# Attention with channel mix: output heads normalised in column layout, maxima turned on VectorE, shifts issued by SyncE

## What was changed

The transposes "ot", "oc" and "s" leave TensorE, and with them the tiles o_rows and inv_den. SyncE moves the 16 channel rows of each head from o_cols to o_c (eight transfers a sequence) and the denominators to dens (four); VectorE takes their reciprocal, SyncE moves the inverses to a row a head and spreads each over 16 partitions (three transfers); VectorE multiplies, ScalarE and VectorE split o_c. VectorE turns the maxima in 32x32 blocks, SyncE moves the shifts in four transfers a group, and the extra row of k_stack holds -1. The tables are dealt anew (mix_r of index 0 moves from step 19 to step 0), q and k are stacked apart, and at the start VectorE computes the first rows and the clears are dealt anew.

```diff
     PE_WORK = {
-        1: [("s", 1, 0)],
-        3: [("ot", 0, -1), ("ot", 1, -1)],
-        6: [("s", 2, 0), ("ot", 2, -1), ("ot", 3, -1)],
-        11: [("s", 3, 0), ("oc", 0, -1), ("oc", 1, -1)],
-        14: [("op", 0, -1)],
-        15: [("op", 1, -1)],
-        16: [("s", 0, 1)],
-        17: [("q", 1, 2)],
+        14: [("q", 1, 2)],
+        15: [("op", 0, -1)],
+        17: [("op", 1, -1)],
...
     ACT_WORK = {
...
+        13: [("hi_o", 0, -1), ("hi_o", 1, -1)],
...
     DVE_WORK = {
-        0: [("k", 1, 1), ("mix_r", 1, 1)],
-        1: [("stats", 0, 2), ("stats", 1, 2)],
-        2: [("stats", 2, 2), ("stats", 3, 2)],
-        3: [("moments", 0, 2), ("moments", 1, 2), ("moments", 2, 2), ("moments", 3, 2), ("ln", 0, 2)],
...
-        14: [("q", 0, 2)],
-        15: [("mix_k", 0, 2), ("op", 0, -1)],
-        16: [("op", 1, -1)],
...
-        19: [("k", 0, 2), ("mix_r", 0, 2)],
+        0: [("k", 1, 1), ("mix_r", 0, 1)],
+        1: [("mix_r", 1, 1), ("stats", 0, 2)],
+        2: [("stats", 1, 2), ("stats", 2, 2)],
+        3: [("stats", 3, 2), ("moments", 0, 2), ("moments", 1, 2), ("moments", 2, 2), ("moments", 3, 2), ("ln", 0, 2)],
+        4: [("turned", 2, 0)],
+        6: [("recip", 0, -1)],
+        9: [("turned", 3, 0)],
+        10: [("mult", 0, -1)],
         11: [("wv", 0, 1)],
+        12: [("mult", 1, -1)],
+        13: [("wv", 1, 1), ("lo_o", 0, -1)],
+        14: [("turned", 0, 1), ("lo_o", 1, -1), ("q", 0, 2)],
+        15: [("q", 1, 2)],
+        16: [("mix_k", 0, 2), ("op", 0, -1)],
         17: [("mix_k", 1, 2)],
+        18: [("op", 1, -1)],
+        19: [("turned", 1, 1), ("k", 0, 2)],
...
+            def move_dens(p, g):
+                e, c = g // 2, g % 2
+                sp.wait_ge(o_copied, GROUPS * p + g + 1)
+                wait(sp, inv_rows_in, 16 * p)
+                sp.dma_start(dens[HALF * c + 32 * e:HALF * c + 32 * (e + 1), :], o_cols[DH::32, g, :]).then_inc(den_in, 16)
+
+            def move_heads(p, e):
+                sp.wait_ge(o_copied, GROUPS * p + 2 * e + 2)
+                wait(sp, o_split, CH * p)
+                for quad in range(4):
+                    r = HALF * e + DH * quad
+                    sp.dma_start(o_c[r:r + DH, :, :], o_cols[32 * quad:32 * quad + DH, 2 * e:2 * e + 2, :]).then_inc(o_in, 16)
+
+            def spread_inverses(p):
+                sp.wait_ge(inv_ready, p + 1)
+                wait(sp, o_inv_in, 32 * p)
+                sp.dma_start(inv_rows[:, :], dens[:, :]).then_inc(inv_rows_in, 16)
+                sp.wait_ge(inv_rows_in, 16 * (p + 1))
+                wait(sp, o_scaled, CH * p)
+                for c in range(CH):
+                    sp.dma_start(o_inv[:, c, :], inv_rows[8 * c:8 * c + 8, :].unsqueeze(1).to_broadcast([8, DH, SEQ])
+                                 ).then_inc(o_inv_in, 16)
+
+            def move_shifts(p, g, parity):
+                sp.wait_ge(maxes_turned[g % 2], 2 * p + g // 2 + 1)
+                rows_of = q_stack[parity][SHIFT_ROW::HALF, 2 * g:2 * g + 2, :].bitcast(f32).rearrange(
+                    "u a (t i k) -> u a t i k", t=TILES, i=4)
+                for i in range(4):
+                    sp.dma_start(rows_of[:, :, :, i, :], shifts[32 * i:32 * i + 16, g % 2, :]).then_inc(shift_in[g % 2], 16)
...
             def turn(b, parity):
                 if has(b + 1):
-                    stack(b + 1, 1 - parity)
+                    if early(b + 1, 2):
+                        fill_ones(1 - parity)
+                    stack("q", b + 1, 1 - parity)
+                if has(b - 1):
+                    move_dens(b - 1, 3)
+                    move_heads(b - 1, 1)
+                if has(b + 1):
+                    stack("k", b + 1, 1 - parity)
+                if has(b):
+                    move_shifts(b, 2, parity)
+                if has(b - 1):
+                    spread_inverses(b - 1)
+                if has(b):
+                    move_dens(b, 0)
+                    move_shifts(b, 3, parity)
+                    move_dens(b, 1)
+                    move_heads(b, 0)
+                if has(b + 1):
+                    move_shifts(b + 1, 0, 1 - parity)
+                if has(b):
+                    move_dens(b, 2)
...
+                if has(b + 1):
+                    move_shifts(b + 1, 1, 1 - parity)
...
+                if kind == "hi_o":
+                    if has(p + 2):
+                        act.wait_ge(filled["kf", 1], p + 3)
+                    else:
+                        act.wait_ge(filled["op", 1], p)
+                    act.wait_ge(o_scaled, CH * p + m + 1)
+                    nc.scalar.copy(mix_k[:, 0, m, :], o_c[:, m, :]).then_inc(o_hi, 1)
...
+                if kind == "recip":
+                    dve.wait_ge(den_in, 16 * GROUPS * (p + 1))
+                    nc.vector.reciprocal(dens[:, :], dens[:, :]).then_inc(inv_ready, 1)
+                if kind == "mult":
+                    dve.wait_ge(o_in, 16 * 2 * 4 * (p + 1))
+                    dve.wait_ge(o_inv_in, 32 * (p + 1))
+                    nc.vector.tensor_tensor(o_c[:, m, :], o_c[:, m, :], o_inv[:, m, :], ALU.mult).then_inc(o_scaled, 1)
+                if kind == "lo_o":
+                    dve.wait_ge(o_hi, CH * p + m + 1)
+                    nc.vector.tensor_tensor(mix_k[:, 1, m, :], o_c[:, m, :], mix_k[:, 0, m, :].bitcast(f32),
+                                            ALU.subtract).then_inc(o_split, 1)
+                if kind == "turned":
+                    for u in range(2):
+                        dve.wait_ge(max_drained[u], GS * (GROUPS * p + m + 1))
+                    wait(dve, shift_in[m % 2], 64 * (2 * p + m // 2))
+                    nc.vector.transpose(shifts[:, m % 2, :], maxes[:, m % 2, :]).then_inc(maxes_turned[m % 2], 1)
...
+                if n == 2:         , at the start, while the weights are split
+                    dve.wait_ge(rstd_ready, 1)
+                    for t in range(TILES):
+                        nc.vector.tensor_scalar(rows[:, t, :], x_in[0][:, t, :], neg_mean[:, t:t + 1], rstd[:, t:t + 1],
+                                                ALU.add, ALU.mult).then_inc(rows_ready, 1)
```

More of the change, by code:

```diff
@@ L96, in attention_and_channel_mix @@
         0: [("k", 1, 1)],
-        2: [("s", 1, 0), ("shift", 1, 0), ("v", 0, 1), ("copy", 3, -1)],
+        1: [("v", 0, 1)],
+        2: [("copy", 3, -1)],
         3: [("v", 1, 1), ("hi_r", 0, 1)],
@@ L101, in attention_and_channel_mix @@
         6: [("kf", 1, 1), ("square", 0, 1)],
-        7: [("s", 2, 0), ("shift", 2, 0), ("copy", 0, 0)],
+        7: [("copy", 0, 0)],
         8: [("r", 0, 1), ("square", 1, 1)],
@@ L105, in attention_and_channel_mix @@
         11: [("xT", 1, 2)],
-        12: [("s", 3, 0), ("shift", 3, 0), ("oc", 0, -1), ("copy", 1, 0)],
-        13: [("oc", 1, -1)],
+        12: [("copy", 1, 0)],
+        13: [("hi_o", 0, -1), ("hi_o", 1, -1)],
         14: [("q", 0, 2)],
[L109 to L112, removed]
+        15: [("q", 1, 2)],
+        17: [("copy", 2, 0)],
+        18: [("hi_k", 0, 2)],
+        19: [("k", 0, 2), ("hi_k", 1, 2)],
     }
     DVE_WORK = {
-        0: [("k", 1, 1), ("mix_r", 1, 1)],
-        1: [("stats", 0, 2), ("stats", 1, 2)],
-        2: [("stats", 2, 2), ("stats", 3, 2)],
-        3: [("moments", 0, 2), ("moments", 1, 2), ("moments", 2, 2), ("moments", 3, 2), ("ln", 0, 2)],
-        4: [("den", 0, -1), ("den", 1, -1), ("ot", 0, -1), ("ot", 1, -1)],
-        7: [("den", 2, -1), ("den", 3, -1), ("ot", 2, -1), ("ot", 3, -1)],
-        11: [("wv", 0, 1)],
-        12: [("oc", 0, -1)],
-        13: [("oc", 1, -1), ("wv", 1, 1)],
-        14: [("q", 0, 2)],
-        15: [("mix_k", 0, 2), ("op", 0, -1)],
-        16: [("op", 1, -1)],
+        0: [("k", 1, 1), ("mix_r", 0, 1)],
[6 more added lines that the diff above has]
+        10: [("mult", 0, -1)],
+        11: [("wv", 0, 1)],
+        12: [("mult", 1, -1)],
+        13: [("wv", 1, 1), ("lo_o", 0, -1)],
+        14: [("turned", 0, 1), ("lo_o", 1, -1), ("q", 0, 2)],
+        15: [("q", 1, 2)],
+        16: [("mix_k", 0, 2), ("op", 0, -1)],
         17: [("mix_k", 1, 2)],
-        18: [("q", 1, 2)],
-        19: [("k", 0, 2), ("mix_r", 0, 2)],
+        18: [("op", 1, -1)],
+        19: [("turned", 1, 1), ("k", 0, 2)],
     }
     POOL_WORK = {
+        0: [("lo_k", 1, 1)],
         4: [("rstd", 0, 2), ("lo_r", 0, 1)],
@@ L141, in attention_and_channel_mix @@
         14: [("d", 1, 2)],
[L142 to L145, removed]
+        17: [("res", 0, 1), ("res", 1, 1)],
+        18: [("lo_k", 0, 2)],
+        19: [("res", 2, 1), ("res", 3, 1)],
     }
@@ L151, in attention_and_channel_mix @@
     bank_of = {
[4 rows of a table removed]
+        ("v", 0): 0, ("v", 1): 2, ("kf", 0): 0, ("kf", 1): 1, ("r", 0): 0, ("xT", 0): 1, ("xT", 1): 2, ("r", 1): 0,
+        ("wv", 0): 0, ("wv", 1): 2, ("q", 0): 0, ("q", 1): 1, ("op", 0): 2, ("op", 1): 1, ("k", 0): 2, ("k", 1): 1,
     }
@@ L192, in attention_and_channel_mix @@
```

(91 more changed lines are left out.)

## The program it belongs to

```python
xn = layernorm(x)
q, k, v = per-head projections of xn
attn = softmax(where(causal, q @ k.T / 4, -inf))       # 512 x 512 a head
a = sum over heads of o_w[h] @ (attn @ v)
xp = xn shifted by one token
r = sigmoid((mu_r * xn + (1 - mu_r) * xp) @ W_r.T)
c = (r * (square(relu((mu_k * xn + (1 - mu_k) * xp) @ W_k.T)) @ W_v.T))
out = x + a + c
```

## The kernel as it stood

| | |
|---|---|
| median of 3 runs | 1753.52 us |
| profiled execution, its own time / its span | 1757.18 us / 1755.4 us |
| TensorE matmul (PE), weight load (PEld) busy | 1676.9 us (96%), 1122.5 us (64%) |
| VectorE (DVE) busy | 1372.5 us (78%) |
| ScalarE (ACT), GpSimd (POOL) busy | 1115.6 us (64%), 1039.7 us (59%) |
| mean granted clock of TensorE | 0.987 of full |
| DMA | 139.70 MB, mean 80 GB/s |
| chain that ended last | PE 85%, DMA 9%, DVE 2%, POOL 2% |

### Profiler output for the unedited kernel

How to read it: one execution, slowest core, us unless ns; L and a number is a source line. 1 busy time by engine, 2 the same in 40 slices (tenths; PEclk the granted TensorE clock), 3 DMA queues, 4 the chain that set the end, 5 groups by cost and what they waited for, 6 DMA issues and landing times.

```text
span 1755.4 us, 39150 instructions
## 1 busy us (share of the span) xinstructions
PE 1676.9 (96%) x13568; PEld 1122.5 (64%) x13568; DVE 1372.5 (78%) x5131; ACT 1115.6 (64%) x1608; POOL 1039.7 (59%) x1582
## 2 busy tenths in 40 slices
PE   4899999999999999999999999999999999999986
PEld 3566666666666666666666666666666666666644
DVE  4777878888778888787888787888778888788862
ACT  3366666666666666666666666666666666666643
POOL 6466566556665656666655656655656655656521
PEclk9899999999999999999999999999999999999988
DMA  4421333332233331233332133332133332133300
GB/s 119 105 57 48 81 98 97 97 86 55 58 96 98 98 95 53 62 86 97 98 98 70 44 83 98 98 97 66 48 83 98 98 98 69 50 78 98 86 14 25
DMA packets 68355, 139.70 MB, mean 80 GB/s; under 512 B 7744, under 2 KB 42688, under 8 KB 68160
## 3 DMA queue, kind: packets, MB, share of 16 engines
q1 hardware_dynamic: 65856, 136.15, 30.7%
q10 hardware_dynamic: 2304, 1.05, 0.2%
HBM read 18.61 MB, written 16.78 MB: 20 GB/s over the span
## 4 chain that ended last, share of the span: by engine, by line
PE 85%; DMA 9%; DVE 2%; POOL 2%; ACT 1%; issue 1%; ACTq 0%; POOLq 0%; DVEq 0%
PE bank L586 38%; PE attn L658 16%; PE top L618 14%; PE score L635 9%; DMA q_stack<-shifts 9%; PE bank L701 2%; PE bank L683 2%; PE bank L706 2%; PE bank L716 2%; DVE top L547 1%; ACT shifts L442 0%; ACT probs L458 0%; POOL rows L316 0%; DVE maxes L547 0%; POOL rstd L310 0%
## 5 line engine op out<-in xcount | busy, mean ns | idle before, releaser
L547 DVE CUSTOM_DVE_ANT_0 top<-top,causal 128x512 f32<-128x512 f32 (+3 forms) x2048 | 950.7, 522 | 331.0 <-PE top L618 316.4
L458 ACT ACTIVATE probs<-score 128x1024 f32<-128x1024 f32 x640 | 661.7, 1034 | 249.1 <-PE score L635 232.1
L360 POOL TENSOR_SCALAR_AFFINE_SELECT probs<-probs 128x256 f32<-128x256 f32 (+1 forms) x896 | 396.0, 455 | 652.1 <-ACT probs L458 646.4
L618 PE MATMUL top<-k_stack,q_stack 63*128 63x512 f32 (+3 forms) x2048 | 345.5, 374 | 12.5 <-DVE maxes L547 12.0
L658 PE MATMUL attn<-probs,v_ones 128*17 128x512 f32 (+3 forms) x4096 | 332.4, 443 | 0.9 <-POOL probs L360 0.9
L635 PE MATMUL score<-q_stack,k_stack 64*128 64x512 f32 (+3 forms) x2048 | 291.8, 327 | 28.6 <-DMA q_stack<-shifts 20.4
L547 DVE DVE_READ_ACCUMULATOR2_ANT maxes<- 128x1 f32 x2048 | 291.3, 142 | 0.0
L618 PEld LDWEIGHTS top<-k_stack,q_stack 63*128 63x128 f32 x2048 | 178.0, 186 | 160.1 <-issue 90.6
L635 PEld LDWEIGHTS score<-q_stack,k_stack 64*128 64x128 f32 x2048 | 181.8, 187 | 50.7 <-DMA q_stack<-shifts 27.9
L658 PEld LDWEIGHTS attn<-probs,v_ones 128*17 128x17 f32 x4096 | 93.2, 98 | 91.5 <-issue 55.0
L586 PE MATMUL bank<-xs,w_q 128*128 128x512 f32 x384 | 110.2, 424 | 10.7 <-POOL xs L320 9.1
(11 more groups left out here) (77 smaller groups left out, 2145.7 us busy)
## 6 DMA issues: line engine op xcount, KB each, us to landing
q_stack<-split_a SPq DMA_DIRECT2D x192, 256.0 KB, 5.8
k_stack<-split_b SPq DMA_DIRECT2D x192, 256.0 KB, 7.0
x_in<-x SPq DMA_DIRECT2D x32, 512.0 KB, 4.3
out<-total SPq DMA_DIRECT2D x32, 512.0 KB, 2.9
q_stack<-shifts ACTq DMA_DIRECT2D x128, 8.0 KB
probs<-wq_t SPq DMA_DIRECT2D x1, 256.0 KB, 4.1
probs<-wk_t SPq DMA_DIRECT2D x1, 256.0 KB, 4.2
probs<-wv_t SPq DMA_DIRECT2D x1, 256.0 KB, 5.4
```

The costliest lines, as they stand in the source:

```text
L360: ins = nc.gpsimd.affine_select(out=view, in_=view, compare_op=ALU.is_ge, fill=0.0, base=0, pattern=[[0, view.shape[1]], [1, P]], channel_ ...
L458: nc.scalar.activation(probs[:, (NS * b + j) % NPB, :, :], score[:, :, :], ACT.Exp).then_inc(exp_done, 1)
L547: ins = nc.vector.tensor_tensor_reduce(out=part, in0=part, in1=causal[:, SEQ - keys:SEQ], scale=1.0, scalar=LOWEST, op0=ALU.add, op1=ALU.m ...
L618: ins = nc.tensor.matmul(top[u][:, at:at + keys], qs[rows_of, at_pair, tile * P:(tile + 1) * P], ks[rows_of, at_pair, 0:keys], start=True, ...
```

## Forecast, written ahead of the run

The prediction took TensorE, busy 96% of the span, to set the pace. From a ceiling of 1630 us, 32 us came back in the first steps and 6 were saved at the start: 1656; predicted 1655 us, range 1612 to 1715.

## On the chip

New time over old: 1.0995, so slower.

The changed kernel takes 1929.7 us (median of 4 runs, 1927.96 to 1931.67) against 1753.18 us: ratio 1.0995, 95% interval 1.0967 to 1.1023. It is slower by a tenth, although TensorE has 896 matmuls fewer.

What follows compares the result with a forecast made beforehand.

Steps and rivals of the forecast that it cites:

- just in time: Group 2's shifts landing before step 9 and the inverses' two successive transfers between steps 6 and 10; taken as causing no wait.
- The transposes leave TensorE, 3.86 us a turn, 124 us, ceiling 1630 us.: On TensorE, a turn loses three slots of eight and four small ones: 3.86 us, over 32 turns 124 us.
- 1 us a turn comes back in the first steps: TensorE waits for VectorE in the shortened first steps, as each top tile has one buffer; 32 us in all.
- SyncE's strict order as the danger.: SyncE gets some 31 more issues a turn, in strict order, behind stack transfers of about 1.05 us issue, 7.0 us landing.
- The way to the other side: 4 us late a turn, 128 us.: SyncE's line late every turn, inverse or shift arriving 4 us late; 128 us more, near 1775 us; 0.09 for slower.
- 6 us saved at the start.: First rows computed on VectorE beside the weights' split; 6 us saved of TensorE's 15.0 us of waits for rows.

## Looking back

### Why the prediction was wrong: the spread of the inverses was taken as just in time

I predicted 1655 us, faster; the kernel took 1929.7, ten per cent slower. The main cause of the measured outcome is one transfer in each of the 32 turns: the inverses of the softmax sums, spread from 16 rows to 128 partitions, arrive about 10.8 us after their issue, VectorE stands 205.1 us in all for them ahead of its multiplication, its maxima come late, and TensorE stands too. With a constant multiplied in place of the inverses, the spread still running, the kernel took 1677.0 us. With the 16 rows placed four partitions apart and nothing else changed it took 1682.0 us, 0.955 of the kernel before.

- *The transposes leave TensorE, 3.86 us a turn, 124 us, ceiling 1630 us.* The mechanism was right, though no run takes out the transposes alone. Without the late spread the change gains 77 us (1682.0 against 1759.3 measured beside it). The other 47 us are only in part located, in the waits of the next point.
- *1 us a turn comes back in the first steps, as VectorE would be too slow.* VectorE was one of two engines that did this, and that the size came out near 1 us a turn is luck. With the rows apart, TensorE's scores of step 3 waited about 0.94 us a turn, 33.6 us in all, for ScalarE's Exp. That Exp came behind a copy of v, which had moved from step 2 to step 1 and there waited 80.8 us in all for TensorE's products with v; the prediction had no such wait. TensorE also stood for VectorE: its weight loads for the maxima waited 79.1 us for VectorE's maxima, 26.3 in the kernel before. With that copy back in step 2 ScalarE's part was gone (5.4 us), yet the time fell at most by 7 us, to 1674.6: TensorE's matmuls for the maxima waited 25.3 us for VectorE instead of 12.9, and VectorE 44.6 us for the spread instead of 15.1.
- *SyncE's strict order as the danger.* In the changed kernel the order cost little. SyncE sent the inverses' rows 0.5 us after the reciprocal (median of 32 turns, at most 1.7). It was held 4.07 us at the issue behind the spread, which otherwise takes 0.6, and it was held as long with the constant in place of the inverses, at 1677.0 us. Only when the late spread was mended did the order begin to count: with the copy of v back in step 2 the rows went out 1.4 us after the reciprocal, and VectorE waited about 1 us a turn.
- *"I take these as just in time."* This is the step that failed. The inverses had two transfers, one after the other, between the reciprocal and the multiplication, and neither had a price. VectorE was ready to multiply 9.0 us after the reciprocal. The spread, which must follow the sending of the rows, went out 3.2 us after the reciprocal; its issue took 1.4 us, and 10.4 us more passed until the data were there: 15.0 us in all, 6.0 us late (medians). The spread, 512 KB read from 8 neighbouring rows at a time, moved 50 GB/s. With the rows four partitions apart the 10.4 us were 4.4, which makes 9.0: then the step would have held, just, and VectorE stood 15.1 us in all, 8.6 of them in the last turn.
- *The way to the other side: 4 us late a turn, 128 us.* The right mechanism, with a chance of 0.09 for slower, but laid to SyncE's line and too small (1656 + 128 is 1784, not 1775). VectorE's wait was 6.4 us a turn and not 4, and it had a second price that I left out. Against the kernel with the constant, TensorE stood idle 162.2 us longer, 5.1 us a turn, and was busy 88.8 us longer with the same matmuls, 2.8 us a turn; together they are the 251.0 us between the profiled spans of 1928.0 and 1677.0 us. The second part is the lower clock, 0.93 on the mean against 0.98 (1674.3 x 0.93 and 1585.5 x 0.98 are nearly equal, 1557 and 1554): in the turn that was read in full TensorE, after standing 4.5 us, was granted 0.50 of its clock, and the w_fv matmuls behind the gap took 2.93 instead of 1.67 us.
- *6 us saved at the start.* Not settled: TensorE's waits for rows went from 15.0 to 12.6 us, and no run isolated the start.

### What to carry to other kernels

When work moves from an engine to DMA, each transfer on the way to a wait needs its own price, by how many source rows it reads and where they lie, not only by its bytes; here the rows that were to be copied out many times had to lie apart. A wait on an engine that was not the bottleneck is paid by the one that is as soon as it is longer than the slack, and the gap of 4.5 us at TensorE was paid again in a lower clock behind it. When one late arrival is removed, the next ones often stand close behind: look at what then ends last before counting on the next gain.

### What the runs showed of the hardware

Two transfers with the same bytes, packets and number of source rows differ by more than two in time with the partitions of these rows alone: in the last turn 10.8 us from issue to landing with the rows on partitions 0 to 15, 4.9 us with the rows on 0, 4, ..., 60. With neighbouring rows about 0.45 of the DMA engines were busy at 50 GB/s, with rows apart 0.5 at some 150 GB/s. The Trainium skill, page SBUF — State Buffer, section on the DMA port swizzle, says that four neighbouring partitions share a port of about 27 GB/s, so that eight reach two: an estimate of 54 GB/s, and the trace's 50 agrees. Which partitions share a way in was not tried beyond this one distance.

Eight source rows kept about half of the engines busy, sixteen about 0.9 of them, with the landing at 3.3 us. The Trainium skill, page DMA: Bandwidth & Descriptors, section on why a DMA increments its semaphore by 16, has the number of engines follow from the slowest dimension of both sides, here 8 with eight source rows and 16 with sixteen; the shares agree.

While the spread from neighbouring rows was under way SyncE's next issue of one small transfer took 4.07 us and the next four 5.56 us; with the rows apart these take 0.67 and 2.21 us.
